# Expert stage: its first two norms made inside the second attention layer, late feed-forward steps moved forward, and a shorter first load wait

### What does this kernel compute?

```python
def _L0_xattn_ref(input, encoder_out, ...):            # 16 heads of 8
    sa = _mha(input, input, ..., causal=True) @ Wo1 + bo1
    out1 = _layernorm(sa + input, ln1_g, ln1_b)
    ca = _mha(out1, encoder_out, ..., causal=False) @ Wo2 + bo2
    out1 = _layernorm(out1 + ca, ln2_g, ln2_b)
    ff = relu(out1 @ W_ff1 + b_ff1) @ W_ff2 + b_ff2
    return _layernorm(ff + out1, ln3_g, ln3_b)

def _moe_layer(x, rw, rb, g, b, w1, b1, w2, b2):       # 4 layers, E = 4 experts, F = 512, top 2
    vals, idx = top_k(softmax(x @ rw + rb), K);  vals = vals / vals.sum()
    xhat = (x - mean(x)) * rsqrt(var(x) + EPS)
    h = gelu(einsum(xhat[None] * g + b, w1) + b1)
    y = einsum(h, w2) + b2
    return sum over experts of comb * (x[None] + y)

x = x + _L0_xattn_ref(_layernorm(x), ctx_1024, ...)
x = x + _L0_ffn_ref(_layernorm(x), ...)                # four _moe_layer in a row
x = x + _L1_xattn_ref(ctx_1024, ctx_1024, _layernorm(x), ...)
x = x + _L1_ffn_ref(_layernorm(x), ...)                # 8 experts, top 2, and a shared one
```

### What does the change do?

Three things are done. The attention layer makes the first norms of the experts' groups 0 and 1 one group sooner (group 6), and in its last group takes the statistics and the roots of the second norms of these two groups; the expert stage only applies them (`early_norm`), group 0 at once and group 1 ahead of the first gates. The late steps of DVE that ran between the experts run earlier, in part ahead of the two norms of the group after next ("the sums" are `combine`); the last feed-forward group runs one or two experts sooner on PE and ACT, and POOL's late adds stand ahead of `begin`. The cast at the program's start no longer waits for the second group of `x`, which has a semaphore of its own, nor for the 512 last columns of the constants (256 KB), which are loaded later.

```diff
+            tfirst = ff.late.tn                        # attention(): tiles kept for the expert stage
...
+        def before_last(g):
+            return isinstance(g, int) and g == NG - 2
...
             if not early:
                 begin(0)
+                if ph == 0:
+                    dve.wait_ge(s.second, 16)
                 begin(1)
...
-                    if ff and last and u in (1, 4):
+                    if ff and before_last(g) and u in (1, 4):
                         dve.wait_ge(s.f_added, u // 4 + 1)
                         ln_stats(dve, ff.first, input_source(u // 4), tfirst[u // 4])
-                    if ff and last and u in (2, 5):
-                        short_aggregate(dve, ff.first, u // 4, tfirst[u // 4])
-                    if ff and last and u in (4, 7):
+                    if ff and last and u in (1, 4):
+                        dve.wait_ge(ff.first.norm, u // 4 + 1)
+                        ln_stats(dve, ff.first, lambda b: seq(Y, u // 4, b), tfirst[u // 4])
+                    if ff and (last or before_last(g)) and u in (2, 5):
+                        short_aggregate(dve, ff.first, u // 4 + (2 if last else 0), tfirst[u // 4])
+                    if ff and before_last(g) and u in (4, 7):
                         short_apply(dve, ff.first, u // 7, input_source(u // 7), lambda b: seq(Y, u // 7, b), tfirst[u // 7])
...
-                if ff and last:
-                    short_root(pool, ff.first, 0, tfirst[0], K.eps, K.power)
+                if ff and (last or before_last(g)):
+                    short_root(pool, ff.first, 2 if last else 0, tfirst[0], K.eps, K.power)
...   (the same for tfirst[1])
         def _(pe):                                     # experts()
             def transposes(l, g, par):
                 n = NG * l + g
-                pe.wait_ge(s.ln.norm, n + 1)
+                if early_normed(n):
+                    pe.wait_ge(late.s.lx.norm, n + 3)
+                else:
+                    pe.wait_ge(s.ln.norm, n - 1)
...
-                if at == (1, 3):
+                if at == (1, 2):
                     pe.wait_ge(late.s.f_read, NG - 1)
                     late.turn(pe, NG - 1, TP)
+                if at == (1, 3):
+                    late.up(pe, NG - 1, 0, TP)
                 if at == (2, 1):
                     pe.wait_ge(s.xh_ready, 4)
-                    late.up(pe, NG - 1, 0, TP)
+                    late.up(pe, NG - 1, 1, TP)
                 if at == (2, 2):
-                    late.up(pe, NG - 1, 1, TP)
-                if at == (2, 3):
                     late.down(pe, NG - 1, TP)
...   (ACT's copy and relus of group 7 move with them)
+            def early_norm(g):
+                short_apply(dve, late.s.lx, 2 + g, lambda b: seq(Y, g, b), lambda b: XS[:, g, b:b + 1, :], late.T.tn[g])
...
                 if at == (0, 0):
                     short_aggregate(dve, late.s.lo, 2 * NG - 1, late.T.tout)
                     late.residual(dve, NG - 3)
-                if at == (0, 1):
                     short_aggregate(dve, late.s.lf, NG - 3, late.T.tff)
-                if at == (0, 2):
-                    late.apply_output(dve)
-                if at == (0, 3):
-                    late.apply(dve, NG - 3)
                 if at == (1, 2):
-                    late.read(dve, NG - 2, TP)
                     late.residual(dve, NG - 2)
-                if at == (1, 3):
                     short_aggregate(dve, late.s.lf, NG - 2, late.T.tff)
-                if at == (2, 2):
+                if at == (2, 0):
                     late.apply(dve, NG - 2)
                 if at == (2, 3):
                     late.read(dve, NG - 1, TP)
+                    late.residual(dve, NG - 1)
+                    short_aggregate(dve, late.s.lf, NG - 1, late.T.tff)
                 if at == (3, 0):
-                    late.residual(dve, NG - 1)
...
+            def late_step_behind_gates(at):            # after gates, ahead of first_norm and norm
+                if at == (0, 1):
+                    late.apply_output(dve)
+                    late.apply(dve, NG - 3)
+                if at == (1, 1):
+                    late.read(dve, NG - 2, TP)
 
-            norm(0, 0, 0)
+            early_norm(0)
             prepare(dve, 0, (0,))
             low(0, 0, 0)
             add_fold(0)
             prepare(dve, 0, (1,))
+            early_norm(1)
             gates(0, 0, 0)
             late.read_output(dve, YB[:, 1, :])
             gates_end(0, 0, 0)
             prepare(dve, 0, (2, 3))
-            norm(0, 1, 1)
...   (POOL, late_step, which now stands only ahead of begin)
                 if at == (0, 0):
                     short_root(pool, late.s.lo, 2 * NG - 1, late.T.tout, K.eps, K.power)
                     short_root(pool, late.s.lf, NG - 3, late.T.tff, K.eps, K.power)
-                if at == (0, 3):
                     late.output(pool, NG - 1)
                     late.add(pool, NG - 3)
-                if at == (1, 3):
+                if at == (2, 0):
                     short_root(pool, late.s.lf, NG - 2, late.T.tff, K.eps, K.power)
-                if at == (2, 3):
                     late.add(pool, NG - 2)
-                if at == (3, 3):
+                if at == (3, 0):
                     short_root(pool, late.s.lf, NG - 1, late.T.tff, K.eps, K.power)
                     late.add(pool, NG - 1)
...   (the program's start)
-                for dst, src in ((group(X, 0), rows_of_x[:, 0:GB, :]), (const, A.const), (cols, A.cols),
-                                 (wa[:, 0], A.wa[:, 0]), (group(X, 1), rows_of_x[:, GB:2 * GB, :])):
+                for dst, src in ((group(X, 0), rows_of_x[:, 0:GB, :]), (const[:, 0:C_END], A.const[:, 0:C_END]),
+                                 (wa[:, 0], A.wa[:, 0]), (cols, A.cols)):
                     sp.dma_start(dst[:], src).then_inc(early, 16)
+                sp.dma_start(group(X, 1), rows_of_x[:, GB:2 * GB, :]).then_inc(second, 16)
...
-                dve.wait_ge(early, 16 * 5)
+                dve.wait_ge(early, 16 * 4)
```

More of the change, by code:

```diff
@@ L256, in shared_late_tiles @@
                  RT=part(6, 2).rearrange("p (c t) -> p c t", c=2), YT=part(8, 1),
-                 tout=short_norm_tiles(sb, "to"), tff=short_norm_tiles(sb, "tf"))
+                 tout=short_norm_tiles(sb, "to"), tff=short_norm_tiles(sb, "tf"),
+                 tn=(short_norm_tiles(sb, "tn0"), short_norm_tiles(sb, "tn1")))
 def attention(nc, block, ps, s, A, ph, NG, X, Y, W, bq, bk, bv, bo, gain, shift, next_bo, CS, ctx_dram, K, causal, ff=None, coming=None):
@@ L297, in attention @@
             YS, YT, RT, F, Fn, tff = ff.late.YS, ff.late.YT, ff.late.RT, ff.late.F, ff.late.Fn, ff.late.tff
-            tfirst = short_norm_tiles(sb, "tn0"), short_norm_tiles(sb, "tn1")
+            tfirst = ff.late.tn
         SA, ST, MA, OB = ps[:, 0:2, :], ps[:, 2:6, :], ps[:, 6, :], ps[:, 7, :]
@@ L1027, in body @@
                 spread(g, par, 3)
-                if ff and last:
-                    short_root(pool, ff.first, 1, tfirst[1], K.eps, K.power)
+                if ff and (last or before_last(g)):
+                    short_root(pool, ff.first, 3 if last else 1, tfirst[1], K.eps, K.power)
                 if not norm_out and not first:
@@ L1291, in layers, with early_normed @@
                 over_groups(eng, NG, lambda g, par, first, last: body(l, g, par, last), 2 if l else 4)
+        def early_normed(n):
+            return isinstance(n, int) and n < 2
         def tail_at(l, g, e):
@@ L1357, in transposes @@
                 if isinstance(n, int) and n == 3:
-                    pe.wait_ge(late.s.yt_ready, NG)
+                    pe.wait_ge(late.s.relu, 2 * NG - 1)
                 if isinstance(n, int) and n == 4:
@@ L1549, in late_step @@
                     late.relu(act, NG - 2, 1, TP)
+                if at == (1, 2):
+                    late.turned_copy(act, NG - 1, TP)
                 if at == (1, 3):
-                    late.turned_copy(act, NG - 1, TP)
+                    late.relu(act, NG - 1, 0, TP)
                 if at == (2, 1):
-                    late.relu(act, NG - 1, 0, TP)
-                if at == (2, 2):
                     late.relu(act, NG - 1, 1, TP)
@@ L1604, in free @@
                         dve.wait_ge(s.x_transposed, n - 1)
-                ln_vector(dve, s.ln, n, lambda b: seq(Y, g, b), lambda b: XS[:, par, b:b + 1, :], tl, free)
+                ln_vector(dve, s.ln, n - 2, lambda b: seq(Y, g, b), lambda b: XS[:, par, b:b + 1, :], tl, free)
+            def early_norm(g):
+                short_apply(dve, late.s.lx, 2 + g, lambda b: seq(Y, g, b), lambda b: XS[:, g, b:b + 1, :], late.T.tn[g])
             def first_norm(g):
@@ L1703, in late_step @@
                     late.read(dve, NG - 1, TP)
+                    late.residual(dve, NG - 1)
+                    short_aggregate(dve, late.s.lf, NG - 1, late.T.tff)
                 if at == (3, 0):
```

(26 more changed lines are left out.)

### Where does the old version spend its time?

One profiled execution on the slowest core, in us unless ns is written; L12 is line 12 of the kernel. 1 busy time (PEld: TensorE's weight loads), 2 busy tenths in 40 slices (PEclk: granted clock), 3 DMA queues, 4 the chain that ended last, 5 costly groups with the idle time before them and its releaser, 6 DMA issues. The chain is left out here.

```text
span 1686.3 us, 41953 instructions
## 1 busy us (share of the span) xinstructions
PE 1595.7 (95%) x16138; PEld 1298.9 (77%) x16138; DVE 960.8 (57%) x3228; ACT 897.9 (53%) x1394; POOL 706.6 (42%) x878
## 2 busy tenths in 40 slices
PE   6999979999879998999999999999999989999798
PEld 4777756666558888898998998989998966666677
DVE  5666655666777656545354444545445356666664
ACT  4766647767433444444444444444444457776553
POOL 3334332445434452842537435273453623223221
PEclk9999979999979999999999999999999999999788
DMA  5000000000000001010000200000000000000000
GB/s 170 3 3 2 3 14 15 8 8 2 10 24 1 1 10 48 2 57 2 1 0 1 70 1 1 0 1 1 2 1 0 1 14 15 14 0 2 7 19 26
DMA packets 18571, 23.62 MB, mean 14 GB/s; under 512 B 1504, under 2 KB 15328, under 8 KB 17376
## 3 DMA queue, kind: packets, MB, share of 16 engines
q1 hardware_dynamic: 18400, 21.27, 3.8%
HBM read 19.17 MB, written 2.10 MB: 13 GB/s over the span
## 5 line engine op out<-in xcount | busy, mean ns | idle before, releaser
L1539 ACT ACTIVATE moe_HT<-ps,moe_B 128x512 f32<-128x512 f32 x512 | 340.2, 692 | 313.0 <-PE ps L1393 312.1
L1668 DVE SCALAR_TENSOR_TENSOR moe_ACC<-ps,moe_G,moe_ACC 128x128 f32<-128x128 f32 x384 | 107.8, 343 | 313.0 <-POOL moe_ACC L1792 213.6
L1408 PEld LDWEIGHTS ps<-moe_W,moe_HT 128*128 128x128 f32 x2048 | 239.7, 194 | 13.2 <-DVE moe_ACC L1668 7.0
L1408 PE MATMUL ps<-moe_W,moe_HT 128*128 128x128 f32 x2048 | 243.6, 278 | 5.3 <-DVE moe_ACC L1668 5.3
L1408 PEld LDWEIGHTS ps<-shared,moe_HT 128*128 128x128 f32 x2048 | 237.3, 192 | 7.1 <-issue 2.7
L1408 PE MATMUL ps<-shared,moe_HT 128*128 128x128 f32 x2048 | 240.5, 276 | 0.0
L1391 PE MATMUL ps<-moe_XH,moe_WH 128*128 128x512 f32 x512 | 216.1, 422 | 0.8 <-ACT moe_HT L1539 0.8
L1782 POOL TENSOR_TENSOR moe_ACC<-Y,moe_SG 128x512 f32<-128x512 f32 x32 | 33.5, 1047 | 413.0 <-DVE moe_SG L1656 403.8
L1393 PE MATMUL ps<-moe_XL,moe_WH 128*128 128x512 f32 x512 | 202.3, 395 | 0.0
L1392 PE MATMUL ps<-moe_XH,moe_WL 128*128 128x512 f32 x512 | 201.6, 394 | 0.0
L758 DVE TENSOR_REDUCE negm_a<-ps 128x8 bf16<-128x1024 f32 x128 | 156.3, 1221 | 54.4 <-PE ps L400 51.0
(11 more groups left out here) (328 smaller groups left out, 3153.9 us busy)
## 6 DMA issues: line engine op xcount, KB each, us to landing
CS<-ctx_d SPq DMA_DIRECT2D x16, 256.0 KB, 2.9
shared<-mw_d SPq DMA_DIRECT2D x4, 1024.0 KB, 5.9
w_first<-mw_d SPq DMA_DIRECT2D x2, 1024.0 KB, 5.3
moe_W<-mw_d SPq DMA_DIRECT2D x2, 1024.0 KB, 5.9
out_d<-last_O SPq DMA_DIRECT2D x8, 256.0 KB, 2.2
rows<-rows_d SPq DMA_DIRECT2D x1, 896.0 KB, 4.6
const<-const_d SPq DMA_DIRECT2D x1, 670.0 KB, 4.1
X<-x_d SPq DMA_DIRECT2D x2, 256.0 KB, 3.5
```

The source lines that it names most:

```text
L1408: ins = pe.matmul(YB[:, e % 2, b * P:(b + 1) * P], HT[:, e % 2, c, b * P:(b + 1) * P], W2[l % 2][:, e, c, :], start=c == 0, stop=c == FC - 1)
L1539: act.activation(HT[:, e % 2, c, :], HB[:, c, :], ACT.Gelu, bias=B1[:, j:j + 1])\
L1668: ins = dve.scalar_tensor_tensor(out=seq(Y, g, b) if e == E - 1 else ACC[:, par, b:b + 1, :], in0=YB[:, e % 2, b * P:(b + 1) * P].unsqueez ...
```

### What were the times without the change?

| | |
|---|---|
| timed runs | 1692.37 us median of 3 (1689.71 to 1692.89) |
| profiled execution | 1688.06 us, its span 1686.3 us |
| busy, share of the span | PE 95%, weight loads 77%, DVE 57%, ACT 53%, POOL 42% |

### What was predicted before the run?

PE, busy 785.94 of 792 us from 570 us to the experts' end, was taken to keep all savings ahead: 8.2 + 2 + 1.2 + 7 - 0.5 + 1.3 = 19.2, less 1, leaves 18.2 us, so 1674.2 us, range 1668.5 to 1680.5.

### Did it help?

Faster: a run takes 0.9% less time than it did.

The changed kernel took 1676.09 us, the median of 4 runs (1672.7 to 1678.39), against 1691.15 us for the kernel before in the same comparison (4 runs). The ratio is 0.991 with a 95% interval of 0.9894 to 0.9927: 15 us less, with 12 to 18 us inside the interval. The profiled execution's span went from 1686.3 to 1673.1 us, 13.2 us less.

The account below looks back on a forecast made before the run.

Parts of the forecast that it names:

- the main cause: Head of the expert stage: PE's largest stall, 8.24 us for group 1's normed rows, goes whole, being applied before the first gates.
- The late steps: Before the late transposition: PE's 5.64 us stall ends as the feed-forward sums' read leaves the two norms; 7 us with slow matmuls.
- the shorter start: Program start: the cast waited until 7.01 us; 512 KB fewer loads ahead of it give 1.5 us, of which 1.3 counted.
- Group 1's wait and the slow matmuls behind it: Expert stage: PE's 8.24 us wait goes, with twelve matmuls at 0.63 instead of 0.39 us; counted 8.2 plus 2 us.
- The first gates: Expert stage, group 0: gates, with gelu following, start about 1.2 us sooner than 472.38, ending PE's 2.47 us wait; counted 1.2.
- a new wait in group 0: Expert group 0: gates, two applies and two norms between two combines, VectorE slowed by POOL's adds; 1 us subtracted.
- PE's 785.94 busy us of 792 behind 570 us: From 570 us to the experts' end PE is almost always busy, so whatever is saved ahead of it stays saved.
- The attention layer: Attention groups: 1.5 us lost in group 6 from added VectorE work, 1 won near the last group's end; net 0.5 lost.

### Why was the prediction right, and where it was off?

The prediction said 1674.2 us, 1668.5 to 1680.5, faster with 0.94; measured were 1676.09 us, 15 us less where it had 18. The direction, the range and the main cause held. The late steps were over-valued, and what the shorter start gave was lost again to the clock, which the prediction didn't count with.

**The main cause.** The gain comes from VectorE no longer making the second norms of the experts' groups 0 and 1 at the head of the expert stage. With this part alone the kernel took 1677.73 us, ratio 0.9921 (0.9904 to 0.9938) to the kernel before, 12 to 13 of the 15 us. In the profiles, from the expert stage's first matmul to the next stage's, the whole change saves 14.5 us of 901.3, and this part alone 9.8. Most of that is group 1's norm: it had stood behind the preparation of four experts' weights, and PE waited 8.24 us for its rows. In the changed kernel the same transposition waits for nothing, and with this norm alone put back the kernel took 1683.61 us, 7.5 us more by the medians and 8.2 in the expert stage of the profile.

**Group 1's wait and the slow matmuls behind it: right.** The prediction counted 8.2 us of wait, 2 of matmuls at the lower clock, and 1.2 from earlier first gates and gelu, 11.4 in all. The granted clock from 490 to 520 us rose from 0.90 to 0.94. Counted from the stage's first matmul, PE's group 1 transposition starts at 21.24 us (484.25 - 463.01) where it was 30.52 (491.97 - 461.45), 9.3 us sooner, and gelu of the fourth expert behind it, at 493.02 for 502.72, 11.3 us sooner. The 2 us were the right size by a wrong working: twelve matmuls at 0.63 for 0.39 us would be 2.9, but the trace of the kernel before has seven of the twelve at the lower level, one between, and four at 0.39. From the transposition to the 32 matmuls behind it, 5.6 us (491.97 to 497.60) became 3.7 (484.25 to 487.90).

**The first gates: more than counted at VectorE, about as counted at PE.** They start 2.4 us sooner after the stage's first matmul, not 1.2. Group 0's norm had been 18 short operations between its statistics and its apply, from 462.37 to 468.18 us; the apply is left of it. But PE waited 2.6 us for gelu at 476.33 where it had waited 0.8, and seven of the twelve matmuls behind the wait then ran at the lower clock: 4.35 us to the next 32 matmuls (476.33 to 480.68) for 2.85 before (477.15 to 480.00). Those 32 matmuls start only 0.9 us sooner.

**The late steps: the step that failed.** The prediction gave 7 us to the read of the feed-forward sums ahead of the two norms, and took only 1 us off for a new wait in group 0. So the part should have given 6 us. It gave 4.7: that much shorter is the expert stage of the whole change than that of the earlier norms alone. The 5.64 us wait did go. But the new wait measured 3.81 us at 513.24, with 32 matmuls in 5.47 us behind it for 3.73 at the full clock: 5.5 us, not 1. Between two combines VectorE took from 492.9 to 512.1 us, for gates, two applies and two norms. One of the applies took 3.15 us beside POOL's operations, where its like took 1.11, and `moe_t_sq` and `moe_t_v` in the norm 1.19 and 1.16 us for 0.16. With the late steps alone moved, norms and loads as before, the kernel took 1691.03 us, ratio 1.001 (0.9992 to 1.0028), from 1.4 us less to 4.7 more: in timed runs this part shows no gain by itself. In the one profile of that kernel the expert stage is 3.0 us shorter.

**Why undoing the new wait doesn't help.** With the two applies and POOL's five late operations of group 0 put back where they were, the new wait is gone, and the kernel took 1676.33 us, the same as the changed one. Its second group's first combine came 5.35 us sooner, its third's only 0.8 us, and PE's waits for combines were 8.5 us in sum for 9.0. The prediction read the stage wait by wait, as if PE alone set its pace. But there is a ring beside PE: the first combine of each group waits for POOL's sums, POOL's sums wait for the gates, and the gates and two norms stand in one list on VectorE. In expert layer 0 of the changed kernel this ring takes 28.7, 31.5 and 31.2 us a group (first combines at 524.33, 553.05, 584.53 and 615.69 us). PE's own work takes 29.5 and 29.1 us for a group with late steps (transpositions at 518.54, 548.04 and 577.09 us, without a wait between) and 26.4 without (718.69 to 745.10 us). So by the third of these groups PE runs into the ring and waits 4.49 us, whatever was saved just before; the kernel before has this wait too, 4.76 us one group later. The prediction had taken PE's 785.94 busy us of 792 behind 570 us to mean that all that is saved ahead of them is kept; most of the missing 6 us is this wait. The late work lies on the ring in either place. Ahead of the sums of group 1 it is VectorE's two applies and what it loses beside POOL; behind them it is POOL's five operations of about 7 us, for which the gates of group 2 wait. That the ring, and not something else, sets the pace there is read from the rows; no run made the ring itself shorter.

**Moving a norm off the ring doesn't help either.** With the second norm of the group after next moved behind the end of the gates in expert layer 0, PE's waits for a combine were gone, but the kernel took 1697.76 us, 21.7 us more than the changed one. The first norm moved in this way ran beside POOL's sums and took 12.6 us for 5.2, and in all PE waited 19.9 us for normed rows. That VectorE is held up by POOL is in the rows: the stretched operation on 4 elements (513.19 us, 1.24 us) ends with the POOL operation beside it (513.13 us, 1.27 us). The Trainium skill, SBUF — State Buffer, "Who interferes with whom", says that the two engines share a port pair as an exclusive lock, and that of two operations which both need it the later one is blocked for the whole of the earlier. The trace agrees, 1.24 us beside 1.27.

**The attention layer: right in sum.** Counted were 1.5 us lost in group 6 and 1 won at the end. The exponentials of group 6 drift by under 0.1 us, those of group 7 by 0.3, and the first matmul of the next stage comes 1.0 us sooner after them. That is 0.6 us won, where the prediction had 0.5 lost.

**The start: 1.07 us of the 1.3 us came, and was not kept.** The cast starts 1.07 us sooner in these two profiles (5.82 to 6.48 us in five profiles with the new loads, 7.01 to 7.60 in three with the old), and the first exponentials 2.0 us sooner. Then the clock stays low longer: from 22 to 33 us 0.53 was granted against 0.70, and the fifth exponential comes 0.5 us later than before. Around 130 us another 0.6 us is lost, and around 250 us 1.2 us, where from 246 to 254 us the granted clock is 0.70 against 0.94; in all the exponentials are then 2.2 us late. That this is the clock of the single execution, and not the change, the kernel with the norms alone shows: it has the old loads and does the same as the kernel before up to there, its granted clock from 246 to 254 us is 0.50, and it is 4.3 us late behind it. With the loads alone changed the kernel took 1688.81 us, ratio 0.9992 (0.9982 to 1.0002), so that 0 to 3 us are left of it over many executions. The Trainium skill, TensorE: Matmul & The Clock Gate, "What's actually happening", says that how many matmuls run slow at a start differs from run to run with the phase of the chip's observation; the profiles here agree, since two kernels with the same loads and the same work up to 420 us show 0.70 and 0.55 in this stretch. All five profiled kernels with the new loads show 0.53 to 0.55, so the new loads may make the late rise likelier; that they cause it isn't shown.

**The sum.** Of the prediction's 18.2 us, 17.4 lay in the expert stage (8.2 + 2 + 1.2 + 7 - 1), which measured 14.5. The start and the attention layers, counted with 0.8 us won, measured 1.56 lost in the profile. That leaves 12.9 of the 13.2 us by which the span is shorter. Of the 2.9 us missing in the stage 1.6 are missing with the norms alone (9.8 for 11.4: some of the 11.3 us won by the fourth expert is lost again by the end of the stage), and 1.3 with the late steps (4.7 for 6).

The three parts run alone give 13.3 us less, 1.7 more and 1.4 less, 13 us in sum, where the whole gave 15; the intervals of some 3 us each cover the difference. In the profiles the late steps are worth 4.7 us with the earlier norms and 3.0 without, but no timed run has a small enough interval to show that they are worth more together.

### What carries over to other kernels?

A wait of the busiest engine is worth what it shows only if the engine that ends it isn't itself part of a ring that is as long as the busiest engine's own work; so before counting in a removed wait, follow one item of the ring (here the first combine) over three or four groups and see whether its spacing shrinks. What paid here is work taken out of the head of the stage, where PE waited for it directly and the ring hadn't closed yet. Before moving short VectorE operations, look at what POOL runs beside their new place.

### What did the runs show of the hardware that wasn't expected?

- A norm of 18 short VectorE operations between its statistics and its apply took 5.2 us with POOL idle and 12.6 us beside POOL's sums; single operations on 4 elements per partition went from 0.16 us to between 0.89 and 1.24, and each of these ended with the POOL operation beside it.
- The granted clock of one and the same stretch, 22 to 33 us, was 0.69 or 0.70 in two profiles and 0.53 to 0.55 in six; what an earlier start had won, 2 us at the first exponential, turned there into 0.5 us lost. From 246 to 254 us it was 0.94 in the kernel before, 0.70 in the changed one and 0.50 in the one with the norms alone, and the last came out of it 4.3 us behind the kernel before.
